# A two-attention transformer block on one core: order of the output product in a tile, token statistics tile by tile, down projection as tokens x outputs

## The diff under test

1. In a tile of the second attention TensorE runs the output product of heads 0 to 7 (`wo_half(0, ...)`) ahead of the first two transposes of the next tile's keys and queries, and ScalarE runs `shares(3)` ahead of the first copy out of those transposes.
2. The layer-norm moments of four tiles at u == 1 are replaced by the statistics of one tile in every tile; the inverse roots of four tiles are taken together with those of the queries' norm at u == 1.
3. The down projection has the activations as stationary operand and the weights as moving operand: 12 matmuls of 256 columns in a step in place of 6 of 512. Its result is tokens x outputs, and VectorE adds it to `X` from PSUM; `yT`, its copy and its transposes are gone.

```diff
@@ ScalarE @@
-                        if st == NT + 2:
-                            output(f, i, 0)
...
-                    output(f, i, 1)
-
-            def output(f, i, k):
-
-                c = (i + f * 2) * 2 + k
-                act.wait_ge(sem("down_mm"), (c + 1) * NT)
-                act.wait_ge(sem("y_tp"), FROM + c * 2)
-                copy(yT[:, :, :], ps[:, 6:8, :], "y_ready")
...
+                    shares(3)
                     transposed(m, 0, nx)
-                    shares(3)
                     transposed(m, 1, nx)
@@ VectorE @@
                     def residual(k):
 
+                        dve.wait_ge(sem("down_mm"), ((i + f * 2) * 2 + (k + 1)) * NT)
                         for m in range(2):
-                            dve.wait_ge(sem("y_tp"), FROM + ((i + f * 2) * 2 + k) * 2 + m + 1)
                             xt = X[:, bass.ds(i * 2 * CT + (k * CT + 2 * m), 2), :]
-                            dve.tensor_tensor(xt, xt, TP[m].rearrange("p (t e) -> p t e", t=2), ALU.add).then_inc(sem("x_updated"), 1)
+                            dve.tensor_tensor(xt, xt, ps[:, 6 + m, :].rearrange("p (t e) -> p t e", t=2), ALU.add)\
+                               .then_inc(sem("x_updated"), 1)
 
                     for st in range(2 * NT):
                         k, t = divmod(st, NT)
+                        if st == NT + 2:
+                            residual(0)
...
-                        if st == NT + 3:
-                            residual(0)
...
+            def tile_moments(x, slot):
+
+                dve.memset(ryy[:, :], 0.0)
+                ch.link(dve.bn_stats(stats[:, slot, :], X[:, x, :]))
+                dve.memset(rtmp[:, :], 0.0)
+                ch.link(dve.bn_aggr(mv[:, slot, :], stats[:, slot, :]))
...
-            def norm_q(m, par):
+            def norm_q(m, par, chunk=None):
 
                 dve.wait_ge(sem("ss"), m * 5 + 5)
+                n = HB
+                if chunk is not None:
+                    n = HB + CT
+                    dve.tensor_scalar(mean[:, bass.ds(chunk * CT, CT)], mv[:, :, 0], 1.0, None, ALU.mult)
+                    dve.tensor_scalar(ssb[:, HB:n], mv[:, :, 1], LN_EPS, None, ALU.add)
                 ch.link(dve.tensor_scalar(ssb[:, 0:HB], ssb[:, 0:HB], RMS_EPS * DB, None, ALU.add))
-                rsqrt(rq[:, :], ssb[:, 0:HB], rqt[:, :])
+                rsqrt(rq[:, 0:n], ssb[:, 0:n], rqt[:, 0:n])
+                if chunk is not None:
+                    dve.tensor_scalar(rstd[:, bass.ds(chunk * CT, CT)], rq[:, HB:n], 1.0, None, ALU.mult)
...
+            for n in range(2):
+                tile_moments(TILES - CT + n, n)
             rope_k(0, 0)
...
                     squares(m, 0)
+                    dve.wait_ge(sem("x_updated"), FROM + c * CT + (DONE_F + u))
+                    tile_moments((t + (TILES - 2)) % TILES, (u - 2) % CT)
                     tokens_low(c * CT + (u + 2), u % 2)
                     rope_k(m, x)
-                    if u == 1:
-
-                        dve.wait_ge(sem("x_updated"), FROM + c * CT + (DONE_F + 1))
-                        moments((c + (CHUNKS - 1)) % CHUNKS)
...
-                    norm_q(m, (u + 1) % 2)
+                    norm_q(m, (u + 1) % 2, (c + (CHUNKS - 1)) % CHUNKS if u == 1 else None)
@@ TensorE @@
                         if t == 0:
-                            pe.wait_ge(sem("y_ready"), FROM + (i + f * 2) * 2 + k)
-                        for hh in range(2):
-                            hs = slice(hh * P, (hh + 1) * P)
-                            last = split_mm(ps[:, 6 + hh, :], wdh[:, t, hs], wdl[:, t, hs], inh[:, st % 3, :], inl[:, st % 3, :],
-                                            t == 0, t == NT - 1)
+                            pe.wait_ge(sem("x_updated"), FROM + updated + i * 4 + 2 * k)
+                        first, end = t == 0, t == NT - 1
+                        for q in range(CT):
+                            o = ps[:, 6 + q // 2, (q % 2) * E:(q % 2 + 1) * E]
+                            qs = slice(q * P, (q + 1) * P)
+                            pe.matmul(o, inl[:, st % 3, qs], wdh[:, t, :], start=first and q % 2 == 0, stop=False,
+                                      skip_group_check=True)
+                            pe.matmul(o, inh[:, st % 3, qs], wdl[:, t, :], start=False, stop=False, skip_group_check=True)
+                            last = pe.matmul(o, inh[:, st % 3, qs], wdh[:, t, :], start=False, stop=end and q % 2 == 1,
+                                             skip_group_check=True)
                         last.then_inc(sem("down_mm"), 1)
-
-                    def output(k):
-                        pe.wait_ge(sem("y_ready"), FROM + (i + f * 2) * 2 + k + 1)
-                        pe.wait_ge(sem("xT_lo"), (2 * i + (n0 + 1 + k)) * 2)
-                        for m in range(2):
-                            for q in range(4):
-                                t, hh = 2 * m + q // 2, q % 2
-                                last = tp(TP[m][:, q * P:(q + 1) * P], yT[:, hh, t * P:(t + 1) * P])
-                            last.then_inc(sem("y_tp"), 1)
...
                     transpose_p(k + 3, 2, [("PT0", k + 3), ("PT1", k + 3)])
+                    wo_half(0, k + 3, ("proj_out", m * 6 + 5))
                     transpose_qk(m, 0, ("PT0", k + 4))
                     transpose_qk(m, 1, ("PT1", k + 4))
-                    wo_half(0, k + 3, ("proj_out", m * 6 + 5))
                     values(k + 3, 2, u)
```

More of the change, by code:

```diff
@@ L42 @@
 FROM = 1
-FROM_ONE = ["y_tp", "pvb", "p_tp", "xn_tp", "qkv_mm", "att_lo", "gelu", "prod", "y_ready", "oT",
+FROM_ONE = ["pvb", "p_tp", "xn_tp", "qkv_mm", "att_lo", "gelu", "prod", "oT",
             "x_updated", "wo_out"]
@@ L266, in build @@
         inl = sb("inl", [P, 3, C], F32R, mid)
-        yT = sb("yT", [P, 2, C], F32, mid)
         mid.close()
@@ L277, in build @@
         sqb = sb("sqb", [P, 2, C], F32, mid)
-        ssb = sb("ssb", [P, 20], F32, mid)
-        rq = sb("rq", [P, HB], F32, mid)
+        ssb = sb("ssb", [P, HB + CT + KVB], F32, mid)
+        rq = sb("rq", [P, HB + CT], F32, mid)
         rqs = sb("rqs", [P, 2, 2, HB // 2], F32, mid)
         rk = sb("rk", [P, KVB], F32, mid)
-        rqt = sb("rqt", [P, HB], F32, mid)
+        rqt = sb("rqt", [P, HB + CT], F32, mid)
         nmx = sb("nmx", [P, 4], F32, mid)
@@ L972, in _ @@
             PER_M = PER_K + 2 * 2 + 2 + RSQRT_LINKS
-            PER_C = CT * (PER_M + 1) + 1 + LN_LINKS
+            PER_C = CT * (PER_M + 1 + 2) + 1
+            def tile_moments(x, slot):
[3 more added lines that the diff above has]
+                ch.link(dve.bn_aggr(mv[:, slot, :], stats[:, slot, :]))
             def token_tile(m, x, par):
@@ L983, in squares @@
                 dve.wait_ge(sem("proj_out"), m * 6 + n + 1)
-                dve.tensor_reduce(ssb[:, 16:20] if n == 0 else ssb[:, 4 * n - 4:4 * n],
+                dve.tensor_reduce(ssb[:, HB + CT:] if n == 0 else ssb[:, 4 * n - 4:4 * n],
                                   sqb[:, n % 2, :].rearrange("p (h d) -> p h d", h=4), AX.X, ALU.add)\
@@ L1009, in norm_k @@
                 dve.wait_ge(sem("ss"), m * 5 + 1)
-                ch.link(dve.tensor_scalar(ssb[:, HB:20], ssb[:, HB:20], 1.0 / DB, RMS_EPS, ALU.mult, ALU.add))
-                rsqrt(rk[:, :], ssb[:, HB:20], rqt[:, 0:KVB])
+                ch.link(dve.tensor_scalar(ssb[:, HB + CT:], ssb[:, HB + CT:], 1.0 / DB, RMS_EPS, ALU.mult, ALU.add))
+                rsqrt(rk[:, :], ssb[:, HB + CT:], rqt[:, 0:KVB])
                 q = qk[:, HB:20, :]
@@ L1014, in norm_k @@
                 dve.tensor_tensor(q, q, r, ALU.mult).then_inc(sem("qk_final"), 1)
-            def norm_q(m, par):
+            def norm_q(m, par, chunk=None):
                 dve.wait_ge(sem("ss"), m * 5 + 5)
+                n = HB
[3 more added lines that the diff above has]
+                    dve.tensor_scalar(ssb[:, HB:n], mv[:, :, 1], LN_EPS, None, ALU.add)
                 ch.link(dve.tensor_scalar(ssb[:, 0:HB], ssb[:, 0:HB], RMS_EPS * DB, None, ALU.add))
-                rsqrt(rq[:, :], ssb[:, 0:HB], rqt[:, :])
+                rsqrt(rq[:, 0:n], ssb[:, 0:n], rqt[:, 0:n])
+                if chunk is not None:
+                    dve.tensor_scalar(rstd[:, bass.ds(chunk * CT, CT)], rq[:, HB:n], 1.0, None, ALU.mult)
                 for b in range(2):
                     for h in range(2):
-                        last = dve.tensor_scalar(rqs[HALF * h:HALF * (h + 1), par, b, :], rq[HALF * b:HALF * (b + 1), h::2],
+                        last = dve.tensor_scalar(rqs[HALF * h:HALF * (h + 1), par, b, :], rq[HALF * b:HALF * (b + 1), h:HB:2],
                                                  -1.0, None, ALU.mult)
@@ L1084, in _ @@
             norm_q(0, 0)
-            assert ch.k == PER_M + 1 + 8, ch.k
+            assert ch.k == PER_M + 1 + 8 + 4, ch.k
             base += ch.k
@@ L1353, in down @@
                             pe.wait_ge(sem("wdl_back"), 16)
```

(6 more changed lines are left out.)

## The computation

```python
x = x + attn_a(layernorm(x))   # 16 heads of 16, one shared key/value head, causal, + bo
x = x + ffn(layernorm(x))      # MLP width 2048, weights unpacked from 4-bit codes
x = x + attn_b(layernorm(x))   # 16 heads of 128, 4 key/value heads, window of 128, RMS norm, rotation
x = x + ffn(layernorm(x))      # the same weights as the first ffn

# ffn
inter = gelu_tanh(xt @ Wg.T) * (xt @ Wu.T)
out   = inter @ Wd.T                      # [tokens, 256]

# attn_b
q, k = rope(rmsnorm(q) * qw), rope(rmsnorm(k) * kw)
attn = softmax(where(mask, q @ k.T * scale, -inf))   # 0 <= q_idx - k_idx < 128
out  = (attn @ v) @ wo.T
```

## Where the time went without the edit

| | before |
|---|---|
| median of three runs | 1796.5 us (1790.36 to 1796.54) |
| profiled execution, its own time | 1794.32 us |
| profiled execution, span of the trace | 1792.5 us |
| granted TensorE clock, mean | 0.934 |
| TensorE busy | 1579.3 us (88%) |
| VectorE busy | 1105.8 us (62%) |
| ScalarE busy | 901.1 us (50%) |
| chain that ended last | PE 71%, DVE 14%, issue 7%, ACT 6% |

### One profiled run, no edit

One profiled execution on the slowest core, in us unless ns is written; L12 is line 12 of the kernel. 1 busy time (PEld: TensorE's weight loads), 2 busy tenths in 40 slices (PEclk: granted clock), 3 DMA queues, 4 the chain that ended last, 5 costly groups with the idle time before them and its releaser, 6 DMA issues.

```text
span 1792.5 us, 27245 instructions
## 1 busy us (share of the span) xinstructions
PE 1579.3 (88%) x8266; PEld 1196.4 (67%) x8266; DVE 1105.8 (62%) x2949; ACT 901.1 (50%) x1931; POOL 57.6 (3%) x61
## 2 busy tenths in 40 slices
PE   3339999779997999999598998988998898999998
PEld 3236555555554888788376776767777676887887
DVE  7967666267654444444777877868787776333333
ACT  5422666426665233333276776776776674333332
POOL 3320000100000000000200000000000000000000
PEclk9566999869999999999799999999999999999999
DMA  6440000000000200000100000000000004000000
GB/s 214 155 191 1 1 1 1 2 1 1 1 1 25 117 1 1 0 0 0 27 1 1 1 2 1 0 1 1 1 0 1 1 1 188 1 12 12 0 12 12
DMA packets 19965, 44.35 MB, mean 25 GB/s; under 512 B 7552, under 2 KB 17408, under 8 KB 18304
## 3 DMA queue, kind: packets, MB, share of 16 engines
q1 hardware_dynamic: 19840, 42.96, 6.4%
HBM read 27.23 MB, written 15.73 MB: 24 GB/s over the span
## 4 chain that ended last, share of the span: by engine, by line
PE 71%; DVE 14%; issue 7%; ACT 6%; DVEq 1%; POOL 0%; ACTq 0%; POOLq 0%
PE ps L1209 12%; PE ps L1211 12%; PE ps L1210 12%; PE ps L1456 5%; PE ps L1156 5%; PE ps L1272 5%; PE ps L1288 4%; PE ps L1301 4%; PE ps L1484 4%; ACT prb L675 2%; PE ps L1447 2%; DVE nmax L876 2%; PE ps L1445 2%; PE ps L1446 1%; PE ps L1250 1%
## 5 line engine op out<-in xcount | busy, mean ns | idle before, releaser
L876 DVE TENSOR_REDUCE nmax<-ps 128x1 f32<-128x512 f32 (+3 forms) x304 | 192.7, 660 | 102.5 <-PE ps L1275 69.7
L946 DVE TENSOR_TENSOR prod<-gel,ps 128x512 f32<-128x512 f32 x128 | 88.0, 688 | 217.3 <-PE ps L1211 215.8
L570 ACT ACTIVATE prob<-ps 128x1024 f32<-128x1024 f32 (+1 forms) x192 | 152.1, 812 | 97.9 <-PE ps L1291 69.8
L498 ACT ACTIVATE inh<-prod 128x512 fp32r<-128x512 f32 x128 | 80.9, 632 | 214.9 <-DVE prod L946 214.9
L1272 PE MATMUL ps<-kTa,qTa 128*128 128x512 f32 (+3 forms) x384 | 161.5, 468 | 9.4 <-DVE nmax L876 6.1
L675 ACT ACTIVATE prb<-prb,nmb 128x192 f32<-128x192 f32 x256 | 113.4, 444 | 111.3 <-DVE nmb L1104 111.2
L601 ACT ACTIVATE gel<-ps 128x512 f32<-128x512 f32 x128 | 76.4, 597 | 152.7 <-PE ps L1211 152.6
L949 DVE TENSOR_TENSOR inl<-prod,inh 128x512 fp32r<-128x512 f32 x128 | 89.2, 697 | 89.4 <-ACT inh L498 89.4
L1288 PE MATMUL ps<-qTa,kTa 128*128 128x512 f32 (+3 forms) x384 | 129.2, 411 | 4.6 <-ACT prob L570 4.6
L1456 PE MATMUL ps<-wTb,oT 128*128 128x256 f32 x528 | 119.5, 379 | 0.7 <-ACT oT L498 0.7
L1288 PEld LDWEIGHTS ps<-qTa,kTa 128*128 128x128 f32 x384 | 71.4, 197 | 60.3 <-ACT prob L570 41.3
(11 more groups left out here) (216 smaller groups left out, 3501.8 us busy)
## 6 DMA issues: line engine op xcount, KB each, us to landing
wb_keep<-wTs SPq DMA_DIRECT2D x1, 5120.0 KB, 18.7
wTb<-wb_keep SPq DMA_DIRECT2D x1, 5120.0 KB, 17.7
wqr<-L_attn_b_wq SPq DMA_DIRECT2D x1, 2048.0 KB, 11.6
wor<-L_attn_b_wo SPq DMA_DIRECT2D x1, 2048.0 KB, 14.5
X<-L_attn_a_x SPq DMA_DIRECT2D x1, 2048.0 KB, 10.3
wd_keep<-wdl SPq DMA_DIRECT2D x1, 2048.0 KB, 6.3
wd_keep<-wdh SPq DMA_DIRECT2D x1, 2048.0 KB, 10.8
wlow_keep<-wgl SPq DMA_DIRECT2D x1, 2048.0 KB, 15.2
```

Source lines behind the costliest of these rows:

```text
L570: act.activation(prob[:, step % 2, 2 * v:2 * v + 2, 0:w], ps[:, 3 + 2 * v:5 + 2 * v, 0:w], ACT.Exp)\
L876: dve.tensor_reduce(nmax[:, i, half, h0:h0 + nh], ps[:, 1 + n % 2, 0:nh * w].rearrange("p (h k) -> p h k", h=nh), AX.X, ALU.max, negate=Tr ...
```

## Forecast, written ahead of the run

TensorE was taken to bound every stage touched. Gains of 20 + 19 + 12 - 1 = 50 us, less 4 us for returning waits, led to a forecast of 1750 us, range 1730 to 1770.

## On the chip

Change in run time: -2.3%.

| | before | after |
|---|---|---|
| median | 1796.52 us (4 runs, 1790.36 to 1796.85) | 1752.56 us (4 runs, 1751.28 to 1755.73) |
| span of the profiled execution | 1792.5 us | 1751.9 us |
| ratio of the times | | 0.9766, 95% interval 0.9740 to 0.9791 |

The kernel became 44 us faster; 1750 us was forecast. The forecast total is nearly met, but two of its parts are not: they miss in opposite directions, as the experiments show.

The account below looks back on a forecast made before the run.

Parts of the forecast that it names:

- Output product first: Second attention: the output product fills TensorE's 1.25 us wait for ScalarE's copy; sixteen tiles give about 20 us.
- Statistics tile by tile: Second attention, u == 1: TensorE's 4.70 us wait for VectorE goes, four tiles about 19 us; two tiles ahead may cost 1 us.
- Down projection: Feed-forward: transposes gone, about 0.9 us in each of eight chunks, and four 1.20 us waits for the copy: 12 us.
- a step stays as it is: Down projection: twelve matmuls of 256 columns take 1.38 us against 1.39 for six of 512, so a step's time is unchanged.
- The 4 us taken off for waits that come back: Second attention: some gain may return as other waits on VectorE, whose queries' norm and rotation come later relative to TensorE; 4 us.
- The other side: Down projection: weight loads not hidden, 0.19 us a matmul, 128 steps grow by 115 us, about 1860 us; slower given 0.03.

Follow-up runs that it names:

- the order alone: Kernel before with only the output product put ahead of the key and query transposes and shares ahead of the first copy out: 1778.80 us against 1799.08, ratio 0.9881.

## Looking back

### Why the time fell, and where the prediction was right and wrong

The main cause: in the second attention TensorE no longer stands still in two places, and behind the longer of these waits (4.70 us, four times) it no longer runs at half speed. With the statistics alone changed, tile by tile in place of four at once, the kernel took 1772.35 us against 1799.08 (26.7 us less); with the output product alone put ahead of the key transposes it took 1778.80 us (20.3 us less); with both and the old down projection 1755.41 us against 1794.60, beside 1754.65 us for the whole change. The down projection is worth little on top.

- **The total.** Forecast were 1750 us, 1730 to 1770; measured were 1752.56. The direction and the range held. That the total came within 3 us is in part luck: one term was too small and another too large, and the two misses cancel. A loss of a few us was rightly taken off for waits that come back.

- **Output product first: forecast 20 us; right in size alone, part of it lost in company.** The forecast was that TensorE fills its wait of 1.25 us for ScalarE's copy with the output product, in sixteen tiles. Alone this edit gave 20.3 us. It did so unevenly, so that the size came out partly by luck (u counts the four tiles of a loop iteration): tiles of u == 2 and u == 3 fell from 34.9 to 33.0 and 33.4 us, for the wait was about 1.6 us in most tiles and 1.25 us only in those with u == 1, one of which the forecast had read; the first tile of each loop iteration kept its length (39.3 to 39.1 us), because the next thing that TensorE needs there comes from VectorE, and the wait for that grew from about 2.5 to 3.7 us. At the end of the loop this edit lost about 3 us: behind a longer wait for VectorE there (2.29 us in place of 1.06) the last output product ran at a granted clock of 0.58 and took 6.30 us in place of 3.72.

- **Statistics tile by tile: forecast 19 us less 1; measured 26.7 us. This is the term that was under-sized.** The step took the 4.70 us wait as the whole cost. But behind it TensorE ran at a granted clock of 0.50 (1.2 GHz) for 5.56 us. With 38 matmuls of no use put into that wait, 4.90 us of them, the clock stayed at 1.00 and the kernel became faster by 11.4 us (1787.73 against 1799.08), though it did more. In the trace such a tile fell from 41.6 us to 39.7 us by the added matmuls (7.8 us in four tiles; where the rest of the 11.4 us lies isn't shown), and to 35.2 us by the statistics. So the price of the wait was its 4.7 us and some 2 us of slow work behind it. The Trainium skill's page "TensorE: Matmul & The Clock Gate", section "HAM oscillation — how this bites in real kernels", names this, work that starts cold behind a wait; the trace agrees, with 0.50. This stretch lay in the trace of the kernel before and could have been read before the forecast. That the one tile's statistics land where VectorE is idle was right: 0.97 us are left of the 1.86 us wait.

- **Down projection: forecast 12 us; measured about 4.5 us by the stages (8.5 us, 4.7 to 10.6, by the times of the edit alone). This term was over-sized, in two steps.** The removal is as forecast: gate follows the down projection at once where the copy and eight transposes stood for about 2 us. The first miss is "a step stays as it is": the twelve matmuls of 256 columns went at 0.120 us each and not at the 0.115 us of the first attention's projection, and a step grew from 4.18 to 4.205 us, 0.025 x 128 = 3 us in all. What sets 0.120 against 0.115 no run shows. Each feed-forward stage gave 3.8 us. The second miss lay behind the stage: with the residual done earlier, VectorE's first token tile of the second attention met a cast and five memsets of GpSimd and took 4.62 us instead of 0.51 (it ended 0.15 us after the last of them; no run took GpSimd's work away); the lead-in grew by 3.1 us in the run with the down projection alone, and by the 1.4 us of two tiles' statistics with the statistics alone (forecast 1).

- **The 4 us taken off for waits that come back: right in kind.** At the values of a tile with u == 2 a wait for VectorE of 0.78 us appeared, and that tile took 34.0 us where the order alone gave 33.0. By the stages the loop gave 41.9 us where the two attention edits alone gave 26.5 and 17.6. At the end of the loop the wait for VectorE at the last values grew from 1.06 to 2.30 us, and the granted clock behind it fell from 1.00 to 0.58 and, when run again, 0.50. That these waits cost clock as well was no part of the forecast.

- **The other side did not come.** It was that weight loads would not hide behind 256 columns, at 0.19 us a matmul. At 0.120 us they did.

- **Open.** The three parts alone sum to 55.5 us; the whole change gave 44.0 and, again, 39.9 us. The overlap in the loop accounts for about 3 us of that; the untouched first attention varies by 4.5 us between executions, and the last output product of the loop by 2.9 us with the granted clock (1.00 or 0.55) between two executions of the same changed kernel. The parts were also all compared with one median of the kernel before, 1799.08 us, where it was 1794.60 us beside the repeated whole. The rest wasn't settled.

### What to carry to other kernels

Price a wait of TensorE by the granted clock of the stretch behind it too: here a 4.7 us wait cost about 6.5 us, and even useless matmuls in the wait made the kernel faster. When a new form of a matmul is costed from a stage that already has it, multiply a difference of a few nanoseconds by all its steps before calling it nothing. And when an engine gets done earlier, look at what it then meets: here an earlier residual brought VectorE's next instruction beside another engine's casts and memsets, and 3.1 us of one stage's 3.8 us were lost.

### What the runs showed of the hardware that was not expected

- Added work that shortens a kernel: 4.90 us of matmuls of no use in each of four waits, 11.4 us less (ratio 0.9933, 0.9917 to 0.9950), with the granted clock behind the wait at 1.00 in place of 0.50.
- A VectorE instruction of 0.51 us that took 4.62 us beside a cast and five memsets of GpSimd and ended 0.15 us after the last. In the kernel before, where the memsets follow one another as closely, the same instruction on the next tile was held for one memset only (1.62 us). What decides between the two isn't shown.
- The same kernel with the same waits, in two executions: behind a wait of 2.30 us at the end of the loop the last output product ran at a granted clock of 1.00 in 3.72 us once, and of 0.55 in 6.67 us the other time.
- Not only behind the longest wait is the clock low. At the start of a chunk TensorE waits 2.55 us for VectorE before the change and 3.73 us after it, and behind that the clock (third number from the end) stays low for part of the next 5 us, so this tile still carries such a cost. The window of the kernel before:

```profile
1055.10:1060.00 4.90, 4.90 (x19) 3.55 (x20) 1.78 (x4) 3.87 (x9) 0.00 (x0) 0.65 0.00 2
```

And of the kernel after:

```profile
1048.59:1054.00 5.41, 5.41 (x21) 4.55 (x22) 3.55 (x10) 3.78 (x9) 0.00 (x0) 0.68 0.00 0
```
